# A new order of TensorE's work in each step of a gated chunk-attention kernel

## What was changed

TensorE: the score products of step n + 1 are made in step n, directly before the `ep` products (only for the chunks c = 1, 2, 3; those of c = 0 stay in their own step). The outputs of step n - 1 are turned at the end of step n, where before they were turned at the start of step n + 1. Y is made in one piece ahead of `pv` turned, where before half of it followed. The state's update goes in between the products of the last pair of the values, and the wait for `ep` comes after the first product with the state. `z` is turned after the rest of V. VectorE masks the scores ahead of the state's update where c > 0, and its share of the sums of the next group moves from c = 1 to c = 2. ScalarE copies V ahead of `z`, rounds the output packs ahead of the square, and its share of the sums moves to c = 2.

```diff
                 if n >= 2:
                     o_high(n - 2)
+                split_high(*EARLY_IN_STEP.get(n, []))
                 if n >= 1:
                     square_o(n - 1)
-                split_high(*EARLY_IN_STEP.get(n, []))
...
+                copy_unit("V", n, v_tok[:, :, :].rearrange("p h v -> p (h v)"))
                 act.wait_ge(rz_done, n + 1)
                 act.activation(rz[:, :, :], bk_u[:, 0:GM].rearrange("p (h m) -> p h m", h=HG), ACT.Copy)\
                     .then_inc(rz_ready, 1)
-                copy_unit("V", n, v_tok[:, :, :].rearrange("p h v -> p (h v)"))
...
-                if c:
+                else:
+                    mask_scores(n)
                     update_hv(n - 1)
...
-                if c == 1 and g + 1 < NG:
+                if c == 2 and g + 1 < NG:
                     sums_low(g + 1)
...
+            def update_states(n):
+                pe.wait_ge(hk_ready, 2 * updates(*divmod(n, NC)) + 2)
+                for a in range(PAIRS):
+                    out_bank = bk_u[:, 256 * a:256 * a + 256]
...
+                    if a == PAIRS - 1 and c < NC - 1:
+                        update_states(n)
+                    if a == 0:
+                        pe.wait_ge(ep_ready, 2 * (n + 1))
                     for e in range(2):
                         mm = pe.matmul(bk_ov[:, 2 * a + e, :], ep[:, e, a, :], v_tok[:, 2 * a + e, :],
                                        start=False, stop=(e == 1))
...
+            def score_products(t):
+
+                for a in range(PAIRS):
+                    for e in range(2):
+                        r = slice(M * e, M * e + M)
+                        mm = pe.matmul(bk_ab[e][:, 0, a, :], kT[r, a, t], qT[r, a, t], start=True, stop=True)
+                mm.then_inc(qk_done, 1)
...
-                if n >= 2:
-                    turn_o(n - 2)
                 if c:
                     by_token("V", n, range(KT // 2))
...
+                if c == 0:
+                    if n:
+                        pe.wait_ge(ep_ready, 2 * n)
+                    score_products(t)
+                if c == 0:
+                    turn_states(g)
+
+                by_token("V", n, range(KT // 2 if c else 0, KT))
+
...
-                    project_y(n - 2, range(HG // 2))
+                    project_y(n - 2)
...
                 mm.then_inc(pvT_done, 1)
-                if n >= 2:
-                    project_y(n - 2, range(HG // 2, HG))
-                else:
+                if n < 2:
                     by_token("G", n, range(KT - 1, KT))
+                if n:
+                    turn_o(n - 1)
+                if c < NC - 1:
+                    score_products(slice((c + 1) * P, (c + 2) * P))
                 pe.wait_ge(pvT_ready, n + 1)
```

More of the change, by code:

```diff
@@ L963, in _, with mask_scores @@
             mask = causal.unsqueeze(1).broadcast_to([P, PAIRS, P])
+            def mask_scores(n):
+                dve.wait_ge(qk_done, n + 1)
+                for e in range(2):
+                    dve.tensor_tensor(qk[:, e], bk_ab[e][:, 0], mask, ALU.mult).then_inc(qk_ready, 1)
             for n in range(STEPS):
@@ L989, in _ @@
                     sum_squares(n - 1)
-                dve.wait_ge(qk_done, n + 1)
-                for e in range(2):
-                    dve.tensor_tensor(qk[:, e], bk_ab[e][:, 0], mask, ALU.mult).then_inc(qk_ready, 1)
                 if c == 0:
+                    mask_scores(n)
                     first_hk(g)
@@ L1288, in turn_x1 @@
                 mm.then_inc(unit_done, 1)
+            def update_states(n):
+                pe.wait_ge(hk_ready, 2 * updates(*divmod(n, NC)) + 2)
+                for a in range(PAIRS):
+                    out_bank = bk_u[:, 256 * a:256 * a + 256]
+                    v, v_high, v_low = (t[:, 2 * a:2 * a + 2, :].rearrange("p h v -> p (h v)")
+                                        for t in (v_tok, v_hi, v_lo))
+                    if n >= SPLIT_FROM:
+                        mm = split_product(pe, out_bank, [((ek_hi[:, a, :], ek_lo[:, a, :]), (v_high, v_low))])
+                    else:
+                        mm = pe.matmul(out_bank, e_tok[:, a, :], v, start=True, stop=True)
+                mm.then_inc(hv_done, 1)
             def values(n):
                 g, c = divmod(n, NC)
-                pe.wait_ge(ep_ready, 2 * (n + 1))
                 pe.wait_ge(unit_read_act, read_count("V", n))
@@ L1312, in values @@
                 mm.then_inc(ov_done, 1)
[L1313 to L1320, removed]
-                        else:
-                            mm = pe.matmul(out_bank, e_tok[:, a, :], v, start=True, stop=True)
-                    mm.then_inc(hv_done, 1)
             def turn_o(n):
@@ L1419, in _ @@
                 mm.then_inc(rz_done, 1)
-                if c == 0:
-                    turn_states(g)
-                by_token("V", n, range(KT // 2 if c else 0, KT))
                 pe.wait_ge(qk_ready, 2 * (n + 1))
@@ L1492, in _ @@
             early, late = slice(0, OWN // 2), slice(OWN // 2, OWN)
-            turn_o(STEPS - 2)
             turn_x1(0)
```

## What the kernel has to compute

```python
def _chunk_abc(q, k, v, s):                     # 16 heads, DK = M = 64, DV = 128
    z = cumlogsumexp(s, axis=2)
    g = exp(concat([z[:, :, :1], z[:, :, :-1]], 2) - z);  p = exp(s - z)
    hk = hk * g_t[:, :, None, :] + k_t[..., None] * p_t[:, :, None, :]     # scan over tokens
    ok = einsum('bhk,bhkm->bhm', q_t * DK ** -0.5, hk);  pv = softmax(ok)
    hv = hv * g_t[..., None] + p_t[..., None] * v_t[:, :, None, :]         # scan over tokens
    ov = einsum('bhm,bhmv->bhv', pv_t, hv)
...
o = o * rsqrt(mean(square(o)) + EPS) * g_norm_weight;  o = o * (g * sigmoid(g))
x = layernorm(x + o @ Wo)
x = layernorm(x + fwht(silu(x @ W1.T) * (x @ W3.T)) @ W2.T)
```

## Where the time went without the edit

| | before |
|---|---|
| median of 3 runs | 620.85 us |
| the profiled execution's own time | 621.35 us |
| its span on the slowest core | 618.8 us |
| TensorE (PE) busy | 606.2 us, 98% |
| VectorE (DVE) busy | 384.4 us, 62% |
| ScalarE (ACT) busy | 257.1 us, 42% |
| GpSimd (POOL) busy | 177.8 us, 29% |
| TensorE's share of the chain that ended last | 93% |
| TensorE's longest wait, at the start | 3.6 us |

### Profiler output for the unedited kernel

One profiled execution on the slowest core, in us unless ns is written; L12 is line 12 of the kernel. 1 busy time (PEld: TensorE's weight loads), 2 busy tenths in 40 slices (PEclk: granted clock), 3 DMA queues, 4 the chain that ended last, 5 costly groups with the idle time before them and its releaser, 6 DMA issues.

```text
span 618.8 us, 8337 instructions; the slowest of 8 cores (617.3 to 618.8 us)
## 1 busy us (share of the span) xinstructions
PE 606.2 (98%) x3236; PEld 507.9 (82%) x3236; DVE 384.4 (62%) x661; ACT 257.1 (42%) x428; POOL 177.8 (29%) x135
## 2 busy tenths in 40 slices
PE   6999999999999999999999999999999999999996
PEld 4688888888888888888888888888887988888885
DVE  3898979798856656466672666726679442333334
ACT  4556634435424332545424455243644341333311
POOL 0000000000100550627514355424752652444301
PEclk9999999999999999999999999999999999999999
DMA  7635342230520330201122021301230433331001
GB/s 225 229 131 177 116 146 78 103 102 1 167 106 1 103 96 7 69 1 68 64 74 69 1 68 35 103 5 64 71 102 1 131 113 98 102 103 35 0 0 69
DMA packets 22134, 50.02 MB, mean 81 GB/s; under 512 B 1744, under 2 KB 10064, under 8 KB 21456
## 3 DMA queue, kind: packets, MB, share of 16 engines
q1 hardware_dynamic: 13264, 41.10, 20.5%
q10 hardware_dynamic: 8832, 8.39, 4.4%
HBM read 44.24 MB, written 5.24 MB: 80 GB/s over the span
## 4 chain that ended last, share of the span: by engine, by line
PE 93%; DVE 4%; DMA 1%; issue 1%; ACT 0%; POOLq 0%; SPq 0%; POOL 0%; DVEq 0%
PE bank L56 14%; PE bank L58 14%; PE bank L57 14%; PE bank L1273 4%; PE bk_ab L56 3%; PE bk_ab L57 3%; PE bk_ab L58 3%; PE bk_ov L1310 2%; PE bk_ok L1440 2%; PE bank L1278 2%; PE bk_ov L56 2%; PE bk_ov L58 2%; PE bk_ov L57 2%; PE bk_ok L57 2%; PE bk_u L58 2%; PE bk_ok L56 2%
## 5 line engine op out<-in xcount | busy, mean ns | idle before, releaser
L490 POOL TENSOR_TENSOR pack_lo<-stage,pack_hi 128x1024 fp32r<-128x1024 f32 x49 | 116.3, 2399 | 313.0 <-ACT pack_hi L546 294.5
L546 ACT ACTIVATE pack_hi<-stage 128x1024 fp32r<-128x1024 f32 x66 | 66.9, 1044 | 30.4 <-PE bk_ov L58 28.2
L56 PE MATMUL bank<-pack_hi,x_hi 128*128 128x512 f32 x124 | 52.5, 424 | 0.0
L58 PE MATMUL bank<-pack_hi,x_lo 128*128 128x512 f32 x124 | 48.9, 395 | 0.0
L57 PE MATMUL bank<-pack_lo,x_hi 128*128 128x512 f32 x124 | 48.6, 392 | 0.0
L56 PE MATMUL bank<-x_hi,pack_hi 128*128 128x512 f32 x116 | 45.6, 393 | 0.0
L58 PE MATMUL bank<-x_hi,pack_lo 128*128 128x512 f32 x116 | 45.2, 390 | 0.0
L57 PE MATMUL bank<-x_lo,pack_hi 128*128 128x512 f32 x116 | 45.1, 389 | 0.0
L766 DVE TENSOR_TENSOR proj<-proj 128x1024 f32<-128x1024 f32 x32 | 37.7, 1219 | 0.0
L56 PE MATMUL bank<-ws_hi,pack_hi 128*128 128x512 f32 x88 | 34.3, 390 | 0.0
L58 PE MATMUL bank<-ws_hi,pack_lo 128*128 128x512 f32 x88 | 34.3, 389 | 0.0
(11 more groups left out here) (329 smaller groups left out, 1629.1 us busy)
## 6 DMA issues: line engine op xcount, KB each, us to landing
stage<-w SPq DMA_DIRECT2D x16, 512.0 KB, 4.0
stage<-wkv SPq DMA_DIRECT2D x12, 512.0 KB, 3.3
stage<-x_pre SPq DMA_DIRECT2D x11, 512.0 KB, 4.0
proj<-w2t ACTq DMA_DIRECT2D x4, 1024.0 KB, 5.5
w2f<-rows ACTq DMA_DIRECT2D x4, 1024.0 KB, 5.7
stage<-wg SPq DMA_DIRECT2D x8, 512.0 KB, 3.4
stage<-wo SPq DMA_DIRECT2D x8, 512.0 KB, 4.3
stage<-w2f SPq DMA_DIRECT2D x8, 512.0 KB, 3.9
```

The source lines that it names most:

```text
L56: pe.matmul(out, a_hi, b_hi, start=(start and n == 0), stop=False)
L58: last = pe.matmul(out, a_lo, b_hi, start=False, stop=(stop and n == len(terms) - 1))
L490: pool.tensor_tensor(lo[:, at], stage_of(name)[0][:, at], hi[:, at], ALU.subtract).then_inc(pack_ready, 1)
L546: act.activation(parts(name)[0][:, span(name)], raw[:, span(name)], ACT.Copy).then_inc(pack_hi_ready, 1)
```

## A guess before measuring

The prediction took TensorE, busy 98% of the span, to be bound by the cost of its matmul order. Savings of 2.1 + 2.8 less 0.7 gave 4.2 us off 620.85, so 616.6 us, between 613.6 and 619.8.

## On the chip

New time over old: 0.9932, so faster.

| | before | after |
|---|---|---|
| median | 621.15 us (4 runs) | 616.79 us (4 runs) |
| ratio to before | | 0.9932, 95% interval 0.9919 to 0.9945 |
| the profiled execution's own time | 621.35 us | 616.61 us |
| its span on the slowest core | 618.8 us | 614.3 us |
| TensorE busy | 606.2 us | 601.2 us |

What follows compares the result with a forecast made beforehand.

Steps and rivals of the forecast that it cites:

- Joining scores and ep saves one entry and one exit: 64-row products on TensorE: side by side, scores and ep save 0.23 us in each of 12 steps, 2.8 us.
- 0.08 us lost at each change from small fp32 matmuls to a split product: TensorE's order: Y in one piece and the update between the values save 26 such changes, 2.1 us.
- At c = 3 some 0.17 us of waiting for ScalarE's copy of pv: Steps with c = 3: only turned outputs cover pv's turning and copy, so TensorE waits in 4 steps, 0.7 us lost.
- TensorE hardly waits for anybody: TensorE in the 16 steps: busy 98% of the span, waits at the start, so hiding waits brings little.
- VectorE's outputs, masks and updates all seem to be in time.: VectorE's jobs at their new places: over a microsecond of slack each, so no loss was counted.
- The way to the other side: Turned outputs ahead of ep wait for gated outputs from GpSimd's roots: 0.5 us in 16 steps, 8 us back, 624.6 us.

## Looking back

### Why the prediction was right, and where its terms were not

The prediction said 616.6 us, and the median is 616.79. The time is right, and so is the idea that TensorE makes the same matmuls and that their order costs. But of the two terms that were to bring the gain, only the joined blocks brought any; the other, 2.1 us, was nothing. That the sum is right to 0.2 us is luck in part: terms that were off went against each other.

**The main cause.** TensorE is busy 98% of the time. The scores of a step and the `ep` products are 64-row matmuls among 128-row ones, and every block of them costs TensorE 0.35 us at its two ends. The change puts them side by side, twelve blocks fewer. The changed kernel with only the turned outputs put between scores and `ep`, so with a block more in 11 steps, took 620.59 us against 616.79, and 0.9998 of the kernel before: the gain was gone. With two blocks more in each of these steps it took 625.44 us. That is 0.35 and 0.39 us a block.

**"Joining scores and ep saves one entry and one exit, 0.23 us, in 12 steps: 2.8 us."** The right step with too small a size. The records of one block were taken as evenly spaced, so the late second pair, 0.21 us after the first where the others follow after 0.11, went unseen, and so did 0.06 us lost by the small transposes behind the block. A block costs 0.35 us; as ep is now followed by a split product, which loses 0.045 us more there, the twelve bring 12 x (0.35 - 0.045) = 3.7 us.

**0.08 us lost at each change from small fp32 matmuls to a split product, 26 of them saved: 2.1 us.** This step failed. It looked at the first split product alone, which does delay its successor by 0.08 us, and not at the small matmul in front of it, which takes 0.08 us less: turned pv took 0.14 us in front of a split product and takes 0.22 in front of another transpose. The changed kernel with Y in two pieces and the update behind the values again took 616.06 us against 616.79 with them in place, where by this term it should have lost 2.1 us: these parts brought nothing.

**At c = 3 some 0.17 us of waiting for ScalarE's copy of pv, four times: 0.7 us.** Right in kind, with 0.11 us each, 0.4 us. The copy ends 0.80 us after the turning starts, as was said, but the turned outputs that cover it take 0.53 us in their new place and not 0.41.

**"TensorE hardly waits for anybody", so no gain from waits.** Missed, and worth 1.3 us. The kernel before waited 0.17 us in front of turned z in each of the four steps with c = 3, for the state's update (its scores last 0.81 us there and 0.65 elsewhere), and 0.28 us twice in front of the next group's scores projection, for VectorE's gate (ep to the next matmul 0.92 us, and 0.65 in the changed kernel). Both are gone: 0.7 and 0.6 us. The second of them, in the kernel before:

```profile
388.05 0.72 PE L1468 MATMUL bk_ab<-pvT,proj 64*128 64x128 f32 x8
388.96 0.50 PE L56 MATMUL bank<-x_hi,ws_hi 128*128 128x512 f32 x1 [0.20 <-DVE gate L872]
```

The sum of what was measured is 3.7 + 0.7 + 0.6 - 0.4 = 4.6 us, some 0.4 more than the kernel gained. The steps with c = 1 or 2 show where: they fell by 0.27 us and not by 0.305, and in them the split products of V and of the gate take 0.045 us longer than before. Why they do is not shown.

**"VectorE's outputs, masks and updates all seem to be in time."** Right for the whole change, and it is no matter of course. The kernel before with only the scores joined to ep took 625.79 us, 4.6 us more than unchanged, because turned z then came 9.8 us late, over twelve steps, for the state's update. With z behind the rest of V as well it took 626.03 us: 9.1 us were now lost in front of the `ok` products, for the masks. With the masks ahead of the update too it took 618.69 us, and most of what was left was 0.6 us in a step with c = 2, where ScalarE rounded two packs ahead of the copy of k and e. So moves that look like side matters let the joining arrive: z late and masks first by these runs, and the packs ahead of the square by the profile alone, as no run moved the packs by themselves. By the sum above they pay little themselves: z late the 0.7 us of its waits, the others nothing.

**The way to the other side** named waits of the turned outputs for the gated outputs, 0.5 us in every step. They did not come: in the changed kernel the turned outputs wait only once, 0.3 us, behind the last step, where the kernel before waited 0.2.

### What to carry to other kernels

When TensorE is busy all the time, count its blocks of matmuls that use fewer rows than their neighbours, and put such blocks side by side; here each was worth about 0.35 us whether it held two products or eight. Judge a seam from both sides, by the distance from the last regular start ahead of it to the first regular start behind it, as a delay behind it may have been gained ahead of it. Matmuls that stand between a product and the wait for what another engine makes of it hide that engine's work. So before moving matmuls, list what they hid, and put that engine's jobs in the order in which TensorE will want them. And read small waits from the distances of starts: the profile's list of waits showed 7.2 us where 9.8 were lost.

### What the runs showed of the hardware

A block's price shows in TensorE's weight loads too. The loads around the joined block of the changed kernel (start us, us of the group):

```profile
354.94 0.47 PEld L1340 LDWEIGHTS bk_t<-cst,ow 128*128 128x128 f32 x4
355.58 0.52 PEld L1348 LDWEIGHTS bk_ab<-proj 64*128 64x128 f32 x8 [0.17 <-issue]
356.02 0.53 PEld L1482 LDWEIGHTS bk_ab<-pvT,proj 64*128 64x128 f32 x8
356.67 0.19 PEld L56 LDWEIGHTS bank<-pack_hi,x_hi 128*128 128x128 f32 x1
```

Inside a kind, loads run ahead of the matmuls: those of ep begin at 356.02 and their matmuls at 356.13. At both ends of the block they don't: the loads of the scores and their matmuls both begin at 355.58, and the load for V begins with its matmul, at 356.67. Counted in the unrounded starts, the last load of one kind and the first of the next are 0.31 us apart, and 0.11 us from one small 128-row load to the next. All 40 changes of the number of rows in the 16 steps of the same core look so: at each the load starts 1 to 3 ns ahead of its matmul, where all but two of the other 128-row loads start 26 ns or more ahead. So in these traces a change of the number of rows is where a load is not hidden behind the matmul ahead of it.

The Trainium skill, "TensorE: Matmul & The Clock Gate", section "The mechanism" of Part 3, says that weight loads are pulled ahead of running matmuls where their row groups don't conflict or where the load goes to the background buffer. The trace agrees in that 128-row loads run ahead within their kind and 64-row ones within theirs; at the change between the two these traces show no load run ahead, and why was not tested. The same section gives matmuls in different row groups as running side by side with starts about 4 ns apart; by that rule pairs of 64-row products overlap, and here the 64-row records do start in twos, 6 to 7 ns apart in `ep`, with 0.11 us to the next two. Which row groups the two records of such a pair use, the trace does not tell.
